# Relative-position attention: band products into the weighing buffers, half-row products of two units in a run, larger DMAs

**Profile.** The page is one execution under the profiler, slowest core; times in us unless marked ns, Lnnn a source line. Parts: engine busy times, 40 slices in busy tenths (PEclk is TensorE's granted clock), DMA queues, the critical chain, the costliest instruction groups (busy, mean ns, idle before and its releaser), DMA issues. The chain is left out here.

```text
span 3120.1 us, 52208 instructions
## 1 busy us (share of the span) xinstructions
PE 2605.2 (83%) x14642; PEld 1421.6 (46%) x14642; DVE 1810.8 (58%) x3828; ACT 1657.7 (53%) x2238; POOL 483.5 (15%) x861
## 2 busy tenths in 40 slices
PE   5993888888888888887888887889888878949997
PEld 3552444444443444343434343444343434438887
DVE  2542665655555656565656555655565556448886
ACT  3431455645454555555655555555555555726676
POOL 0001111101010101111101010111011111046664
PEclk8995798988788878898988888988898889979999
DMA  7986555545454545555545554545454545233331
GB/s 221 342 319 184 150 159 141 163 134 148 135 147 132 148 136 148 142 154 141 161 136 147 141 146 138 160 137 140 134 162 134 149 141 158 60 107 99 105 98 41
DMA packets 428403, 463.16 MB, mean 148 GB/s; under 512 B 86933, under 2 KB 390758, under 8 KB 428134
## 3 DMA queue, kind: packets, MB, share of 16 engines
q1 hardware_dynamic: 370934, 386.26, 42.3%
q0 software_dynamic: 44160, 64.62, 8.1%
q10 hardware_dynamic: 13040, 8.80, 1.0%
HBM read 244.73 MB, written 213.39 MB: 147 GB/s over the span
## 5 line engine op out<-in xcount | busy, mean ns | idle before, releaser
L788 ACT ACTIVATE probs<-weigh_ps 128x1024 f32<-128x1024 f32 x1024 | 1049.4, 1026 | 839.9 <-PE weigh_ps L928 835.8
L829 DVE CUSTOM_DVE_ANT_1 ring_ps<-ring_ps,band_all,partial_max 128x512 f32<-128x512 f32 x1008 | 726.7, 757 | 563.0 <-PE ring_ps L892 270.5
L892 PE MATMUL ring_ps<-keys,queries 48*128 48x512 f32 x2048 | 943.6, 518 | 74.2 <-DVE partial_max L819 53.9
L819 DVE TENSOR_REDUCE partial_max<-ring_ps 128x1 f32<-128x512 f32 x1024 | 659.2, 685 | 468.7 <-PE ring_ps L892 467.1
L928 PE MATMUL weigh_ps<-queries,keys 50*128 50x512 f32 (+3 forms) x2688 | 834.8, 420 | 0.0
L892 PEld LDWEIGHTS ring_ps<-keys,queries 48*128 48x128 f32 x2048 | 391.1, 207 | 551.2 <-issue 224.8
L945 PE MATMUL sum_ps<-probs,values 128*32 128x512 f32 x4096 | 636.4, 698 | 0.2 <-ACT probs L788 0.2
L880 PE MATMUL ring_ps<-rel_terms,queries 48*128 48x256 f32 x1024 | 242.3, 322 | 261.8 <-DVE row_max L829 233.0
L915 PE MATMUL weigh_ps<-ident,band_all 128*128 128x128 f32 x2048 | 416.3, 322 | 48.8 <-issue 48.8
L776 ACT ACTIVATE band_out<-ring_ps 128x512 f32<-128x512 f32 x512 | 303.1, 593 | 287.2 <-PE ring_ps L880 269.3
L915 PEld LDWEIGHTS weigh_ps<-ident,band_all 128*128 128x128 f32 x2048 | 244.3, 157 | 393.6 <-ACT probs L788 252.7
(11 more groups left out here) (107 smaller groups left out, 1559.9 us busy)
## 6 DMA issues: line engine op xcount, KB each, us to landing
band_scr<-band_out SPq DMA_DIRECT2D x512, 256.0 KB, 3.7
band_all<-band_scr SPq DMA_DIRECT2D x256, 256.0 KB, 3.6
band_all<-band_scr SPq DMA_DIRECT2D x256, 128.0 KB, 2.4
keys<-k_scr POOLq DMA_DIRECT2D x128, 240.0 KB, 8.7
k_scr<-k_parts SPq DMA_DIRECT2D x16, 1792.0 KB, 8.4
q_scr<-q_parts SPq DMA_DIRECT2D x16, 1024.0 KB, 6.3
queries<-q_scr SPq DMA_DIRECT2D x128, 128.0 KB
keys<-k_scr POOLq DMA_DIRECT2D x128, 120.0 KB, 3.5
```

What stands on the lines that cost most here:

```text
L788: nc.scalar.activation(probs[:, u % 4], weigh_ps[u % 2][:], ACT.Exp).then_inc(s_pr, 1)
L819: nc.vector.reduce_max(first, src[:], AX_X).then_inc(s_seen, 1)
L829: nc.vector.tensor_tensor_reduce(out=both, in0=both, in1=bias, scale=1.0, scalar=first, op0=ALU.add, op1=ALU.max, accum_out=row_max[:, til ...
L892: nc.tensor.matmul(dst[:], query_rows(c, h, ROWS, tile * P, (tile + 1) * P), key_rows(c, h, ROWS, c0, c0 + 512), start=True, stop=True, ti ...
```

**Old kernel.**

- median of 3 runs: 3144.74 us (3119.3 to 3159.11)
- the profiled execution, time and span: 3121.76 us, 3120.1 us
- its granted TensorE clock, mean: 0.875
- PE busy: 2605.2 us (83%)
- DVE busy: 1810.8 us (58%)
- ACT busy: 1657.7 us (53%)
- POOL busy: 483.5 us (15%)
- DMA: 463.16 MB, mean 148 GB/s

**Task.**

```python
scores = einsum('bhid,bhjd->bhij', qh / 4, kh)
rel = clip(j - i, -64, 64) + 64
bias = take_along_axis(einsum('bhid,rd->bhir', qh, rel_pe), rel)
attn = softmax(scores + bias)
out = (attn @ vh) @ out_w.T + out_b
x = layernorm(x + out)
x = layernorm(x + ffn(x))      # ffn: weights alpha * sign(w), exact gelu
```

**Patch.** Band products go to `weigh_ps`, one per pair of row tiles for both heads, and only in the second half of a step. The ring holds looks and turned maxima alone. The band's DMAs cover two heads each (half as many, twice the size) and are issued earlier relative to their use. Queries are loaded from GpSimd's queue, not SyncE's; the sums are stored by one DMA of 128 partitions, not by four of 17. In the first half of a step the two units of a pair follow each other with no weighted sum between. Weighted sums lag by two pairs, with eight `probs` buffers instead of four. VectorE writes a maximum for each half row, and combines them by one more reduction per half step.

```diff
             LOOK_AHEAD = 24
-            BAND_AHEAD = 36
+            BAND_STEPS = 3
             BANDS_OUT = 4
+            PROBS = 8
+            LOWEST = -3.0e38
             RING = 3
             LOOPS = (G - 4) // SLOTS
             FIRST, LAST = 1, 1 + LOOPS * SLOTS
             VCOLS = NT * HG * VC
             LOADS = 2 * HG
+            READS = (2, 1, 1, 3)
...
+            probs = sb("probs", [P, PROBS, HG, 512], F32)
...
-            def bands_at(step, u):
-                return u % 2 == 0 and 0 <= step * UNITS + u + BAND_AHEAD < G * UNITS
-
-            TURN_AT = {3: 0, 11: 1}
+            TURN_AT = {4: 0, 11: 1}
...
+            def bands_at(step, m):
+
+                return m >= QT and 0 <= step + BAND_STEPS < G
...
-            def chunk_index(step, u):
-                return (step * UNITS + u + BAND_AHEAD) // 2
+            def band_index(step, m):
+                return (step + BAND_STEPS) * NM + m - QT
...
+                        if step >= 0:
+                            what = ("scores", step * UNITS + u)
+                            weigh_of[what], weigh_before[what] = weighs % 2, in_weigh[weighs % 2]
+                            in_weigh[weighs % 2] = what
+                        weighs += 1
+                    if bands_at(step, m):
+                        what = ("band", band_index(step, m))
+                        weigh_of[what], weigh_before[what] = weighs % 2, in_weigh[weighs % 2]
+                        in_weigh[weighs % 2] = what
...
+                def write_bands(i, n):
+
+                    c, m = n // NM, n % NM
+                    sp.wait_ge(s_be, cnt(i, NM, n + 1))
+                    sp.dma_start(flat(band_scr, band_base(c, m), [[BAND_ROW, P], [P * BAND_ROW, HG * 2], [1, 2 * P]]),
+                                 band_out[:, n % BANDS_OUT].rearrange("p h e c -> p (h e) c")
+                                 ).then_inc(s_bw[n % BANDS_OUT], 16)
+
+                def read_bands(i, n):
+                    c, m = n // NM, n % NM
+                    sp.wait_ge(s_bw[n % BANDS_OUT], cnt(i, 16 * NM // BANDS_OUT, 16 * (n // BANDS_OUT + 1)))
...
-                o_heads = o_scr.rearrange("b h r t -> (b h) r t")
-
                 def store_sums(i, c):
                     sp.wait_ge(s_ws, cnt(i, 1, c + 1))
-                    for h in range(HG):
-                        for g in range(2):
-                            r0 = (h * 2 + g) * 32
-                            sp.dma_start(o_heads[(i * SLOTS + c) * HG + h, :, g * 512:(g + 1) * 512],
-                                         weighted_s[r0:r0 + VC, c % 2]).then_inc(s_ho[c % 2], 16)
+                    rows = o_scr.rearrange("b h g r t -> (b h g r) t")
+                    sp.dma_start(rows[bass.ds((i * SLOTS + c) * P, P)], weighted_s[:, c % 2]).then_inc(s_ho[c % 2], 16)
 
                 def unit(i, step, u):
-                    if u == 1 and 0 <= step and step + 3 < G:
-                        if step > 0:
-                            sp.wait_ge(s_sc, cnt(i, 2 * UNITS, step * 2 * UNITS))
-                        load_queries(sp, i, step + 3)
-                    if u == 2 and step > 0:
+                    m = u // 2
+                    if u == 5 and step > 0:
                         store_sums(i, step - 1)
-                    if u == 4 and turns_at(step, 3):
+                    if u == 5 and turns_at(step, 4):
                         load_minus_max(i, step, 0)
                     if u == 12 and turns_at(step, 11):
                         load_minus_max(i, step, 1)
-                    if bands_at(step, u):
-                        write_band(i, step, u)
-                    n = chunk_index(step, u) - 2
-                    if u % 2 == 0 and 0 <= n < G * CH:
-                        read_band(i, n)
-
-                for c in range(3):
-                    load_queries(sp, 0, c)
+                    if u == 0 and bands_at(step - 1, NT - 1):
+                        read_bands(i, band_index(step - 1, NT - 1))
+                    if u % 2 and bands_at(step, m):
+                        if bands_at(step, m - 1):
+                            read_bands(i, band_index(step, m - 1))
+                        write_bands(i, band_index(step, m))
...
-                    pool.wait_ge(s_seen, cnt(i, HG * UNITS, HG * (c * UNITS + (g + 1) * NT)))
+                    pool.wait_ge(s_rm, done)
...
+                    if 0 <= step and step + 3 < G:
+                        if step > 0:
+                            pool.wait_ge(s_sc, cnt(i, 2 * UNITS, step * 2 * UNITS))
+                        load_queries(pool, i, step + 3)
...
                 def copy_band(i, n):
-                    act.wait_ge(s_bp, cnt(i, CH, n + 1))
+                    act.wait_ge(s_bp, cnt(i, NM, n + 1))
                     if n >= BANDS_OUT:
-                        act.wait_ge(s_bw[n % BANDS_OUT], cnt(i, 16 * CH // BANDS_OUT, 16 * (n // BANDS_OUT)))
-                    nc.scalar.activation(band_out[:, n % BANDS_OUT],
-                                         ring_ps[slot_of["band", n]][:].rearrange("p (a c) -> p a c", a=2),
-                                         ACT.Copy).then_inc(s_be, 1)
+                        act.wait_ge(s_bw[n % BANDS_OUT], cnt(i, 16 * NM // BANDS_OUT, 16 * (n // BANDS_OUT)))
+                    nc.scalar.activation(band_out[:, n % BANDS_OUT].rearrange("p h e c -> p h (e c)"),
+                                         weigh_ps[weigh_of["band", n]][:], ACT.Copy).then_inc(s_be, 1)
 
...
+                    if turns_at(step, u):
+                        copy_turned(i, turn_index(step, u))
                     if step >= 0:
                         act.wait_ge(s_sc, cnt(i, 2 * UNITS, 2 * (step * UNITS + u + 1)))
-                        nc.scalar.activation(probs[:, u % 4], weigh_ps[u % 2][:], ACT.Exp).then_inc(s_pr, 1)
-                    if u == 1 and step > 0:
+                        nc.scalar.activation(probs[:, u % PROBS], weigh_ps[weigh_of["scores", step * UNITS + u]][:],
+                                             ACT.Exp).then_inc(s_pr, 1)
+                    if u == 3 and step > 0:
                         copy_sums(i, step - 1)
-                    if turns_at(step, u):
-                        copy_turned(i, turn_index(step, u))
-                    if bands_at(step, u):
-                        copy_band(i, chunk_index(step, u))
+                    if u % 2 and bands_at(step, u // 2):
...
+                    g, e = tile // QT, tile % QT
                     for h in range(HG):
-                        src = ring_ps[slot_of["look", HG * n + h]]
-                        first = partial_max[:, tile % 2, h:h + 1]
+                        src = ring_ps[:, slot_of["look", HG * n + h]]
+                        dst = partial_max[:, g, h, e, half:half + 1]
+                        if half == 0:
+                            reads = 16 * READS[tile // 2]
+                            if tile % 2 == 0 and h == 0:
+                                dve.wait_ge(s_b[tile // 2], cnt(i, reads, (c + 1) * reads))
+                                dve.sem_inc(s_passed, 1)
+                            dve.wait_ge(s_look, cnt(i, HG * UNITS, HG * n + h + 1))
+                            nc.vector.reduce_max(dst, src, AX_X).then_inc(s_seen, 1)
+                            if h == 0 and li % NT == 0 and n > 0:
+                                row_maxima(i, n)
+                            continue
                         dve.wait_ge(s_look, cnt(i, HG * UNITS, HG * n + h + 1))
-                        if half == 0:
-                            nc.vector.reduce_max(first, src[:], AX_X).then_inc(s_seen, 1)
-                            continue
-                        j = tile // 2 * HG + h
-                        reads = 16 * (2, 1, 1, 3)[tile // 2]
-                        dve.wait_ge(s_b[j], cnt(i, reads, (c + 1) * reads))
-                        dve.wait_ge(s_seen, cnt(i, HG * UNITS, HG * (n - 1) + h + 1))
                         dve.sem_inc(s_passed, 1)
-                        mine = band[:, c % SLOTS, tile, h]
+                        mine = band[:, c % SLOTS, tile // 2, h, tile % 2]
                         bias = flat(no_band, 0, [mine.ap[0], [mine.offset - no_band.offset, 2], [1, 2 * P]])
-                        both = src[:].rearrange("p (a c) -> p a c", a=2)
-                        nc.vector.tensor_tensor_reduce(
-                            out=both, in0=both, in1=bias, scale=1.0, scalar=first, op0=ALU.add, op1=ALU.max,
-                            accum_out=row_max[:, tile // QT, h, tile % QT:tile % QT + 1]).then_inc(s_seen, 1)
+                        both = src.rearrange("p (a c) -> p a c", a=2)
+                        nc.vector.tensor_tensor_reduce(out=both, in0=both, in1=bias, scale=1.0, scalar=LOWEST,
+                                                       op0=ALU.add, op1=ALU.max, accum_out=dst).then_inc(s_seen, 1)
+
+                def row_maxima(i, n):
+
+                    g = (n // NT - 1) % 2
```

(237 more changed lines are left out.)

32 lines of the change are left out of this document (12 added, 20 removed).

**Predicted.** It took TensorE's stream, broken by a stall once per step, as the bound: 384 us saved by shorter steps, less about 80 for band copies, plus perhaps 50 from ring waits, net about 335; likeliest 2800 us, range 2660 to 2980.

**Effect.** Faster: a run takes 14.6% less time than it did.

The median of four runs each fell from 3132.02 to 2677.41 us, by about 455 us: 0.8536 times the time before, 95% interval 0.8466 to 0.8606. The profiled execution took 2678.85 us (span 2677.1).

What follows compares the result with a forecast made beforehand.

Steps and rivals of the forecast that it cites:

- Where the time was lost: Attention stage: VectorE waits ahead of the band's add, 237.0 us in 58 waits; TensorE behind it, 224.3 us.
- Why the read was late: Band's read from HBM: held up on a queue filled by query loads and narrow stores; its issue took 2.53 us.
- a third reason why the stall should go: First band reads of a step: issued 14 units ahead of their use, not 7 to 9.
- The low clock behind a stall: Attention stage: clock 0.88 over 400 us with stalls, 1.00 undisturbed; should go with the stall.
- The step was to fall by 6.0 us: Attention stage: all 64 steps at 31.1 instead of 37.1 us, saving 384 us.
- the loop's turn and the low clock that stay: Attention stage: the loop's turn-round and some low clock remain after the change, some 19 us.
- band copies in the weighing buffers: 256 band copies of 1.03 us now hold a weighing buffer; a third exposed costs about 80 us.
- the ring waits: TensorE's ring banks: waits there vanish and give perhaps 50 us back.

**Why the prediction was right, and where it missed.**

The prediction was 2800 us, range 2660 to 2980; measured were 2677.41, near the low end.

*Where the time was lost: right.* It said that once per step VectorE waits for a band read from HBM that lands late, and that TensorE stands behind it. The main cause of the gain is shown: with only the query loads moved from SyncE's to GpSimd's queue and the sums stored by one DMA of 128 partitions, the old kernel took 2712.11 us instead of about 3130, which is 418 of the 455 us. The whole change without these two took 3075.40 us.

*Why the read was late: the place right, the mechanism too loose.* It said that query loads and narrow stores fill the queue. The queue was not full: in the stalls the DMA engines' busy share was 0.07 at 24 GB/s, about one engine of 16. A store of 17 partitions is carried by a single engine, 1.33 us each, four in a row, and every wide DMA behind them waits for its share on that engine. In the stall that ended at 1383.33 us, 30 of the 32 shares of the reads waited for had landed by 1378.17; the last two came at 1382.80 and 1383.16, after the last narrow store at 1381.83. The old stores, kept as four DMAs but widened from 17 to 32 partitions, took the time to 2789.64 us although they moved more. The query loads moved alone gave 2714.15 us. What counts is how much a transfer puts on one engine.

*Issuing the reads earlier: a partial cure at best.* It was named as a third reason why the stall should go. The band four units earlier, alone, gave 2950.42 us, 180 of the 455 us, and with the queue relieved 2703.98 against 2712.11 us. In the changed kernel with the old loads and stores the band reads were in time, but TensorE waited 230.5 us for the queries instead.

*The low clock behind a stall: right.* These windows of the kernel before show a stall, the 3 us after it and the 9 us after it (length, busy and count of PE, PEld, DVE, ACT, POOL; clock, DMA share, GB/s):

```profile
1305.00:1310.00 5.00, 0.71 (x8) 0.27 (x4) 0.00 (x0) 1.02 (x1) 0.00 (x0) 1.00 0.59 173
1311.00:1314.00 3.00, 2.62 (x11) 1.83 (x11) 1.47 (x4) 0.60 (x1) 0.00 (x0) 0.50 0.84 249
1311.00:1320.00 9.00, 8.62 (x45) 4.17 (x45) 5.21 (x13) 4.22 (x6) 0.00 (x0) 0.65 0.50 148
```

The granted clock is still full, 2.4 GHz, while TensorE idles, 0.71 us of work in 5. When it works again the clock is 0.50, which is 1.2 GHz, and the mean over 9 us is 0.65. What this costs can be read from the stage. The first line is the old kernel, the second the old kernel with only the loads and the stores changed, the third the whole change:

```profile
1000.00:2000.00 1000.00, 845.77 (x4931) 411.05 (x4931) 583.65 (x1261) 546.89 (x708) 101.66 (x286) 0.87 0.53 145
1000.00:2000.00 1000.00, 926.95 (x5957) 463.58 (x5949) 703.43 (x1519) 656.78 (x854) 190.91 (x468) 0.97 0.65 179
1000.00:2000.00 1000.00, 877.24 (x6072) 424.90 (x6072) 685.50 (x1613) 671.29 (x743) 198.81 (x485) 0.97 0.68 182
```

At 27 instructions of ScalarE a step the first two did 26.2 and 31.6 steps. So a step fell from 38.1 to 31.6 us. In it TensorE was busy 32.3 us before and 29.3 us after, with 188 matmuls in both, and idle 5.9 and 2.3 us. Of the 6.5 us per step about 3.6 are idle time, and the rest is the same work done faster at the higher clock; over 64 steps these are about 230 and 190 us. This is read from the traces, whose matmul ends are modelled; no run isolated the clock.

*The size: too small by about 120 us, 335 forecast against 455.* Two terms of the sum were off. The step was to fall by 6.0 us, from 37.1 (a window of 400 us) to 31.1, 384 us in all, less some 19 us for the loop's turn and the low clock that stay. Over 1000 us it fell from 38.1 to 31.6 us with the loads and stores changed alone, and 418 us came, 53 more; it was mainly the step before that was put too short. And band copies in the weighing buffers less the ring waits were put at a loss of 30 us; together with all else that is left of the change they came to a gain of 35 us (2712.11 to 2677.41).

*Why the large rest of the change is worth only 35 us.* This is read from the traces, not tested. Compare the last two of the windows above, both at a clock of 0.97. At 27 and 23 instructions of ScalarE a step, the old order keeps TensorE busy for 29.3 us per step, the new for 27.2 us. The new order saves 2.1 us of TensorE's work per step, but its idle time grew from 2.3 to 3.8 us. In 181 waits, 161.3 us in 1900 or 2.6 us per step, TensorE stands after a band product until ScalarE has finished the exp of a weighing buffer; the old ring did not have these waits, and its own small ones, 66 us, went. The forecast that a third of 256 band copies, 80 us, would be exposed was half of what these waits are.

**What to carry to other kernels.**

Look at the number of rows of every DMA that shares a queue with a critical one. Stores of 34 KB with 17 rows, or loads whose source is a doubled array, can hold back all that follows on the same DMA engine, although the queue looks half empty. Pad the rows (here from 17 to 32), or move the transfer to another queue. The mark in a trace is a wait with "issue" as its releaser during which the DMA share is near 0.07 at some 20 to 27 GB/s. Find such a wait before reordering the compute: here two small edits were worth 418 us, and the rebuilt schedule 35.

**What the runs showed of the hardware that was not expected.**

- A store of 17 partitions was carried by one DMA engine: 34 KB in 1.33 us, 26 GB/s. All transfers of the same queue together reached 350 to 430 GB/s in the slices just ahead of a stall.
- A DMA of 128 partitions behind such stores had nearly all its shares down 4 to 5 us before the last one. Of 400 band writes in the old kernel, 157 had their last share over 1 us behind the 15th, 4.2 us in the median; with the stores widened to 32 partitions 24 of 464, with the query loads moved 46 of 479.
- Two burdens on one engine, 5.3 us of stores and an estimated 5.0 us of query loads per step, do not add up in the time: moving the loads gave 410 us, widening the stores to 32 partitions 334, and moving the loads with one wide store 418.
- Each turn of the loop over four steps costs a wait that nothing in the profile explains, 14 in the stage from 300 us on: in the kernel before 48.8 us in all ahead of a TensorE transpose, after the change 67.5 us in all on VectorE. The change moved it, and no run isolated it. The Trainium skill says in "Runtime: NRT & Kernel Launch", section "Instruction fetch mechanics", that a taken branch out of the buffered instructions waits for a fetch; 14 waits at loop turns fit that, and no run here shows more.
